# The last feed-forward's layer norm, turns and weight dequantisation moved into the attention before it

### What is the reference?

```python
x = x + L3_xattn(ctx_768, _layernorm(x), mask)      # 2 heads of 64; keys: 77 of the context and 128 latents
x = x + L3_ffn(_layernorm(x))

def L3_ffn(x, w_gate, w_up, w_down):                # int32 weights, 384 hidden features
    wg, wu, wd = (w.astype(x.dtype) * (1.0 / 127.0) for w in (w_gate, w_up, w_down))
    return (silu(x @ wg.T) * (x @ wu.T)) @ wd.T
```

### What was edited?

VectorE takes the statistics of the finished pair n-3 at the end of step n. GpSimd makes rstd and the shift -mean*rstd at the end of its step n, behind the gathers. ScalarE applies them to pair n-4 at the start of its step n, ahead of the exponentials; TensorE turns the pair, and ScalarE copies it into `fold`, from which the feed-forward multiplies. VectorE dequantises both weights at the end of the attention phase. The last feed-forward has no front any more. TensorE's and ScalarE's loops run to step 19.

```diff
+        ffn_in = fold[:, :]
+        plain = xnT[:, 0, 2 * P:4 * P].rearrange("p (t d) -> p t d", t=2)
+        f_shift = sb("f_shift", [P, 2, g3])
...
+                at_least(pe, s.f_xt_sb, m - 5)
...
+            def turn_plain(m):
+
+                pe.wait_ge(s.f_xn, m + 1)
+                at_least(pe, s.f_xt_sb, m)
+                for i in range(g3):
+                    ins = pe.transpose(bank[0][:, (2 + i) * P:(3 + i) * P], plain[:, i, :], ident[:, :])
+                ins.then_inc(s.f_xt_ps, 1)
...
                     turn_input(n + 1, 1 - u)
+                if within(n, 4, N3 + 4):
+                    turn_plain(n - 4)
...
+            def apply_plain(m, u):
+
+                act.wait_ge(s.f_shift, m + 1)
+                at_least(act, s.f_xt_ps, m)
+                for i in range(g3):
+                    ins = nc.scalar.activation(plain[:, i, :], tile(m * g3 + i), ACT.Identity,
+                                               bias=f_shift[:, u, i:i + 1], scale=rstd[:, u, 2 + i:3 + i])
+                ins.then_inc(s.f_xn, 1)
+
+            def copy_plain(m):
+
+                act.wait_ge(s.f_xt_ps, m + 1)
+                nc.scalar.copy(ffn_in[:, ds(m * g3 * P, g3 * P)], bank[0][:, 256:512]).then_inc(s.f_xt_sb, 1)
+
             def step(n, q):
                 u = q % 2
+                if within(n, 4, N3 + 4):
+                    apply_plain(n - 4, u)
                 if within(n, 2, N3 + 2):
                     act.wait_ge(s.shift, n - 1)
...
                     copy_input(n + 1, 1 - u)
+                if within(n, 4, N3 + 4):
+                    copy_plain(n - 4)
...
+            def root_plain(m, u):
+
+                pool.wait_ge(s.f_mv, (m + 1) * g3)
+                at_least(pool, s.f_xn, m - 1)
+                pool.tensor_tensor(ve[:, u, 2:4], mv[:, u, 2:4, 1], epss[:, 0:g3], ALU.add).then_inc(s.f_ve, 1)
+                pool.wait_ge(s.f_ve, m + 1)
+                pool.tensor_tensor(rstd[:, u, 2:4], ve[:, u, 2:4], mhalf[:, 0:g3], ALU.pow).then_inc(s.f_rstd, 1)
+                pool.wait_ge(s.f_rstd, m + 1)
+                pool.tensor_tensor(f_shift[:, u, :], mv[:, u, 2:4, 0], rstd[:, u, 2:4], ALU.mult).then_inc(s.f_l_ps, 1)
+                hold(pool, s.f_l_ps, m + 1)
+                pool.tensor_scalar(f_shift[:, u, :], f_shift[:, u, :], -1.0, None, ALU.mult).then_inc(s.f_shift, 1)
...
                     gather(n + 4, u)
+                if within(n, 3, N3 + 3):
+                    root_plain(n - 3, 1 - u)
...
+            def stats_plain(m, u):
+
+                at_least(dve, s.f_shift, m - 1)
+                hold(dve, s.x, m + 1)
+                for i in range(g3):
+                    dve.bn_stats(bnst[:, u, 2 + i, :], tile(m * g3 + i)).then_inc(s.f_bn, 1)
+                hold(dve, s.f_bn, (m + 1) * g3)
+                for i in range(g3):
+                    dve.bn_aggr(mv[:, u, 2 + i, :], bnst[:, u, 2 + i, :]).then_inc(s.f_mv, 1)
...
                     apply(n + 2, u)
+                if within(n, 3, N3 + 3):
+                    stats_plain(n - 3, 1 - u)
 
             steps(dve, step, N3 + 3, 4, 5)
+            dve.wait_ge(loads.ffn3, 16 * 2)
+            dve.tensor_scalar(w1[:, 0, 0:768], lay3.w1i, 1.0 / 127.0, None, ALU.mult)
+            dve.tensor_scalar(w2[:, 0, 0:3, :], lay3.w2i, 1.0 / 127.0, None, ALU.mult)
             phase_end(dve)
...
-            pe.wait_ge(f.load, 16 * 2)
-
-            front_pe(pe, f)
+            if f.ranks:
+                pe.wait_ge(f.load, 16 * 2)
+                front_pe(pe, f)
...
-                                                xall[:, ds(g * G * P, G * P)], start=True, stop=True)
+                                                (xall if f.ranks else fold)[:, ds(g * G * P, G * P)],
+                                                start=True, stop=True)
...
-            front_act(act, f)
+            if f.ranks:
+                front_act(act, f)
...
-            front_pool(pool, f)
+            if f.ranks:
+                front_pool(pool, f)
...
-            dve.wait_ge(f.load, 16 * 2)
-            if f.layer == 3:
-
-                w1i, w2i = lay3.w1i, lay3.w2i
-                dve.tensor_scalar(w1[:, 0, 0:768], w1i, 1.0 / 127.0, None, ALU.mult)
-                dve.tensor_scalar(w2[:, 0, 0:3, :], w2i, 1.0 / 127.0, None, ALU.mult).then_inc(s.w0, 1)
-
-            front_dve(dve, f)
+            if f.ranks:
+                dve.wait_ge(f.load, 16 * 2)
+                front_dve(dve, f)
```

More of the change, by code:

```diff
@@ L145, in __init__ @@
         self.second_added = self.kt_sb
-        self.bn2, self.mv2, self.ve2, self.rstd2, self.xn2 = self.l_ps, self.lg, self.gt_ps, self.gt_sb, self.bb_ps
+        self.f_bn, self.f_mv, self.f_ve, self.f_rstd, self.f_shift = self.gb, self.gt_ps, self.gt_sb, self.bb_ps, self.bb
+        self.f_xn, self.f_xt_ps, self.f_xt_sb, self.f_l_ps, self.f_lg = self.up_ps, self.act, self.h, self.l_ps, self.lg
         self.vt_ps, self.vt_sb = self.qkv_ps, self.sq
@@ L1136, in step @@
                     ins.then_inc(s.o_ps, 1)
-            steps(pe, step, N3 + 3, 4, 7, by=4)
+            steps(pe, step, N3 + 4, 4, 8, by=4)
             phase_end(pe)
@@ L1150, in copy_input @@
                 act.wait_ge(s.xt_ps, m + 1)
+                at_least(act, s.f_xt_ps, m - 4)
                 at_least(act, s.qkv_ps, m - 1)
@@ L1198, in step @@
                     nc.scalar.copy(oT3, bank[7][:, 0:2 * P]).then_inc(s.o_sb, 1)
-            steps(act, step, N3 + 2, 4, 6, by=4)
+            steps(act, step, N3 + 4, 4, 8, by=4)
             phase_end(act)
@@ L1501, in ffn_pe @@
                 pe.wait_ge(s.lg, NG)
-            pe.wait_ge(s.xall, NG)
+            if f.ranks:
+                pe.wait_ge(s.xall, NG)
             pe.sem_inc(s.y_ps, 2)
             def expert(e, p, i):
-                if f.experts == 1:
-                    pe.wait_ge(s.w0, 1)
-                else:
+                if f.experts > 1:
                     pe.wait_ge((s.w0, s.w1)[p], i * 48 + 48)
```

### What does the profiler show before the change?

The page is one execution under the profiler, slowest core; times in us unless marked ns, Lnnn a source line. Parts: engine busy times, 40 slices in busy tenths (PEclk is TensorE's granted clock), DMA queues, the critical chain, the costliest instruction groups (busy, mean ns, idle before and its releaser), DMA issues.

```text
span 1586.9 us, 26529 instructions
## 1 busy us (share of the span) xinstructions
PE 1296.6 (82%) x7807; PEld 1033.2 (65%) x7808; DVE 875.7 (55%) x2484; ACT 699.2 (44%) x1677; POOL 393.7 (25%) x569
## 2 busy tenths in 40 slices
PE   7999957539979999999986999877229993787488
PEld 6999854327768999999975666556116662565355
DVE  3888866501006777777776366677302233776443
ACT  4666622214426666666652234343003342666331
POOL 1111224730005333333301000022340005664200
PEclk9999956569989999999995699896559997999689
DMA  7200010313310000000003000000031110000001
GB/s 184 111 0 0 1 41 27 114 63 94 113 54 23 13 14 12 12 13 12 12 25 142 2 9 10 1 1 23 20 103 38 41 38 23 16 14 7 1 14 40
DMA packets 56614, 58.59 MB, mean 37 GB/s; under 512 B 12673, under 2 KB 46513, under 8 KB 55409
## 3 DMA queue, kind: packets, MB, share of 16 engines
q1 hardware_dynamic: 50411, 45.26, 9.4%
q0 software_dynamic: 6144, 12.60, 2.7%
HBM read 35.98 MB, written 21.86 MB: 36 GB/s over the span
## 4 chain that ended last, share of the span: by engine, by line
PE 45%; issue 13%; DVE 10%; ACT 4%; POOL 4%; DVEq 1%; DMA 1%; POOLq 1%; ACTq 0%; SPq 0%
PE banks L376 9%; PE banks L1519 5%; PE banks L484 4%; PE banks L499 4%; PE banks L1976 4%; PE banks L1527 3%; POOL slots_x L1698 3%; PE banks L525 2%; PE banks L511 2%; PE banks L1994 2%; DVE sb_X L2107 2%; ACT sb_raw L1165 1%; PE banks L1376 1%; DVE sb_bnst L310 1%; PE banks L1986 1%
## 5 line engine op out<-in xcount | busy, mean ns | idle before, releaser
L376 PE MATMUL banks<-sb_ctxT,sb_fold 96*128 (+1 forms) x1536 | 251.4, 300 | 9.6 <-POOLq L286 9.0
L376 PEld LDWEIGHTS banks<-sb_ctxT,sb_fold 96*128 96x128 f32 x1536 | 218.1, 194 | 10.7 <-POOLq L286 9.1
L484 PE MATMUL banks<-sb_work 128*128 128x128 f32 x960 | 135.9, 278 | 2.0 <-issue 1.8
L318 POOL TENSOR_TENSOR sb_ve<-sb_mv,sb_epss 128x1 f32<-128x1 f32 (+1 forms) x104 | 20.4, 197 | 447.3 <-DVE sb_mv L313 447.2
L580 ACT COPY sb_work<-banks 128x256 f32<-128x256 f32 (+1 forms) x160 | 78.1, 488 | 106.4 <-PE banks L511 103.6
L484 PEld LDWEIGHTS banks<-sb_work 128*128 128x128 f32 x960 | 119.9, 191 | 4.7 <-issue 2.1
L1527 PEld LDWEIGHTS banks<-sb_w,sb_hid 128*128 128x128 f32 x704 | 88.8, 192 | 42.2 <-issue 25.9
L1519 PE MATMUL banks<-sb_xall,sb_w 128*128 (+1 forms) x224 | 111.4, 616 | 2.1 <-DVE sb_X L2080 1.2
L1698 POOL DMA_INDIRECT slots_x<-sb_xall,sb_raw x96 | 92.3, 962 | 83.5 <-DVE sb_raw L1773 29.4
L2107 DVE SCALAR_TENSOR_TENSOR sb_X<-banks,sb_gates,sb_X 128x128 f32 (+1 forms) x256 | 82.4, 349 | 45.7 <-PE banks L1527 29.4
L677 DVE TENSOR_REDUCE sb_top<-banks 128x6 f32<-128x462 f32 (+1 forms) x160 | 85.8, 536 | 38.7 <-PE banks L499 37.4
(11 more groups left out here) (251 smaller groups left out, 2698.4 us busy)
## 6 DMA issues: line engine op xcount, KB each, us to landing
slots_x<-sb_w SPq DMA_DIRECT2D x4, 1024.0 KB, 14.5
sb_w<-in_L_w SPq DMA_DIRECT2D x16, 256.0 KB, 3.0
sb_score<-slots_x SPq DMA_DIRECT2D x16, 256.0 KB, 2.8
slots_y<-sb_silu SPq DMA_DIRECT2D x16, 256.0 KB, 2.3
sb_raw<-in_L_w SPq DMA_DIRECT2D x1, 4096.0 KB, 14.1
sb_score<-slots_x SPq DMA_DIRECT2D x39, 64.0 KB, 1.8
slots_y<-sb_silu SPq DMA_DIRECT2D x39, 64.0 KB, 1.6
sb_fold<-in_L_w SPq DMA_DIRECT2D x1, 2048.0 KB, 18.7
```

Source lines behind the costliest of these rows:

```text
L376: ins = pe.matmul(dst[:, 2 * i * S2:2 * (i + 1) * S2], fold_w[:, (h + i) * P:(h + i + 1) * P], ctxT[:, ds(first_seq * S2, 2 * S2)], start= ...
L484: ins = pe.matmul(bank[7][:, 0:D], probsT[:, i * P:(i + 1) * P], vals[:, i * P:(i + 1) * P], start=(i == 0), stop=(i == a.wide // P - 1))
```

### How fast was the old version?

| what | where in the trace | value |
|---|---|---|
| busy over the span | PE, DVE, ACT, POOL | 82%, 55%, 44%, 25% |
| last attention, 1420 to 1440 | busy of 20 us: PE, DVE, ACT, POOL | 14.43, 14.56, 13.91, 13.68 |
| end of the attention and front, 1500 to 1520 | busy of 20 us: PE, DVE, ACT, POOL | 11.11, 13.44, 8.59, 7.43 |
| granted TensorE clock | 1420 to 1440; 1500 to 1520; 1540 to 1560 | 1.00; 0.50; 1.00 of full speed |
| bn_stats and bn_aggr of one tile | DVE L310, L313 | 281 ns, 161 ns |
| small add of the root | POOL L318 | 197 ns |
| copy of 128 x 128 | ACT L1185 | 299 ns |

### What did the forecast say?

The prediction took a chain of hand-overs, closed into a loop by the new wait, to bound the attention. Its terms summed as 1588 + 68 + 5 - 22.5 = 1638; it predicted 1637 us, range 1612 to 1652.

### What happened to the run time?

Slower: a run takes 3.0% more time than it did.

The changed kernel takes 1637.24 us (median of four runs, 1634.69 to 1639.0), the kernel before 1587.78: a ratio of 1.0303, 95% interval 1.0289 to 1.0318, so 3.0% slower. The profiled execution of the changed kernel has a span of 1633.0 us, 46.1 more than before.

What follows compares the result with a forecast made beforehand.

Steps and rivals of the forecast that it cites:

- no engine was full in the attention: Attention before the change: no engine is full, a chain of hand-overs sets the pace, 9.0 us a pair.
- VectorE's maximum released the exponentials: Attention before the change: ScalarE's exponentials, 1418.71 and then 1427.73 us, are released by VectorE's maximum.
- the front of the feed-forward: Between attention's last add and first multiplications: 25.3 us, of which 2.7 us hand-over stays, giving back about 22.5 us.
- The loop in the nine steps with gathers: Attention: exponentials wait for GpSimd's shift behind the gathers; a pair takes some 14.3 us, 5.3 more, in nine steps.
- statistics on VectorE lead the loop where there are no gathers: Later attention steps: statistics after VectorE's apply lead the chain, about 4 us more in each of five steps.
- The cost of the last pair: End of the attention: the last pair's norm, turn and copy add some 5 us before the phase ends.
- The way to the other side: Attention: GpSimd's shift is ready in time, only the tail's 5 us is paid, about 1571 us; chance of faster 0.07.

### Why was the prediction right, and where its terms were off?

The main cause: the apply of the plain norm was put ahead of the exponentials in ScalarE's list, one step behind the add that finishes a pair, and that closed a loop. Exponentials and squares on ScalarE, their sums on VectorE, GpSimd's step from the root of the queries and keys to its two gathers and the plain norm's root and shift, ScalarE's apply and the next exponentials then follow each other, and a step of the attention takes 14.35 us instead of 8.99. With all the same work, but each pair applied, turned and copied one step later, the step is 9.04 us and the kernel takes 1571.91 us, 1.0% less than before (1588.22) instead of 3.0% more. With the wait kept, but ScalarE's apply and copy and TensorE's turn left out, it still takes 1624.11 us, 36 of the 49 us of loss. So the wait makes the loss; of the work, the apply of 0.8 us counts because it lies in the loop.

The forecast was 1637 us, 1637.24 were measured. That it came so close is in part luck: in the profiled executions the loss is 46.1 us, where the forecast's terms add up to 50.5, and the medians happen to lie 49.5 apart; the runs of the changed kernel spread from 1634.69 to 1639.0 us.

- That no engine was full in the attention and that VectorE's maximum released the exponentials: right, though for the second the waits of the kernel before have it in 11 of the 16 steps only. The later apply runs in ScalarE's idle time ahead of the exponentials and adds 0.05 us to the step.
- That the front of the feed-forward, 25.3 us from the last add to the first multiplication, would go but for the hand-over and the last pair's norm: right. The gap is 5.9 us in the changed kernel, and 5.9 again with the later apply.
- The loop in the nine steps with gathers, forecast at 14.3 us, took 14.35. Its parts: from the exponentials to the end of the gathers of the same step it was 11.75 us in the trace before and 11.77 after (1427.11 to 1438.88); four GpSimd operations forecast at 1.75 us took 1.7 (1438.91 to 1440.60), the apply forecast at 0.7 took 0.8.
- That statistics on VectorE lead the loop where there are no gathers: right. There GpSimd waits for them in the changed kernel, 2.29 us in the fourth of the five steps, and with the root moved ahead of the gathers the steps that have them fell to 12.92 us, and the kernel took 1622.80 us. Its size was off for the last three of five steps. The prediction added 4 us to all five; the trace has 12.84 and 12.73 us in two and 12.0 to 12.1 in three, some 3.2 us over before; there VectorE has no input norm of a later pair to make ahead of the statistics. All fourteen steps together were forecast at 68 us more and took 65.65 more.
- The cost of the last pair, forecast at 5 us beside a hand-over of 2.7, so 7.7: the gap of 5.88 us and a way from the last exponentials to the last add that grew from 10.6 to 12.1 us, so by 1.6, make 7.4.
- Not foreseen: the feed-forward's multiplications took 68.9 us instead of 70.0. With the later apply they took 70.0 again, so it isn't the missing front that does it.
- The way to the other side, GpSimd ahead of ScalarE by enough, with about 1571 us: not in this kernel, as the apply idled up to 4.5 us for the shift. But it is what one more step of distance makes of it, at 1571.91 us.

The Trainium skill, "Perfetto Trace Analysis", section "Optimization Strategy", says that performance may be improved by interleaving regimes that have different busiest engines. In the kernel before that held: over the attention TensorE was the busiest (118.72 of 171.54 us, VectorE 107.07), in the front VectorE (18.45 of 25.32 us, TensorE 8.89). Both outcomes were measured for the same interleaved work: 1571.91 us with the later apply, 1637.24 us with the earlier one.

The same section of the Trainium skill advises finding an engine's gaps and what ends each, and making that dependency start sooner or complete faster. The trace agrees: ScalarE's gap of 4.25 us named GpSimd's shift, and with the shift made sooner, ahead of the gathers, it was 2.41 us. What closed it was to ask for the shift one step later.

### What carries over to other kernels?

Before moving work into a software pipeline, ask in which step, and where in it, each new wait's producer stands: a consumer at the head of a step whose producer is the tail of the step before can close a loop through every engine in between, however small the work. Add up that loop (here 14.35 us against a step of 9.0), and if it is longer than the step, give the pair one more step of distance, which here cost no more than 0.05 us a step. Free time on the engines (30% of ScalarE from 1420 to 1440 us before) says that the work fits, not that it can start in time. Then look at the waits again: with the later apply GpSimd waited 7.4 us in all for VectorE ahead of the queries' and keys' root, where it had waited 31.9, so there is little room left on GpSimd for more.

### What did the runs show of the hardware?

TensorE's granted clock over the attention was 0.73 in the changed kernel, 0.88 before and 0.91 with the later apply. It is a consequence here, as the loop runs through ScalarE, VectorE and GpSimd: the chain that ended last holds no TensorE work from 1346 to 1536 us of the changed kernel.

Less expected was the start of the feed-forward. The changed kernel's first run of multiplications took 12.14 us at a granted clock of 0.87, against 13.38 us at 0.79 before. The changed kernel's window comes first:

```profile
1564.13:1576.28 12.15, 12.14 (x26) 5.47 (x27) 3.36 (x5) 4.16 (x6) 0.00 (x0) 0.87 0.01 1
```

```profile
1516.86:1530.24 13.38, 13.38 (x26) 5.88 (x27) 3.45 (x5) 4.46 (x7) 0.00 (x0) 0.79 0.01 1
```

The clock was 0.50, the lower of its two levels (1.2 GHz), in the gap ahead of both. Why it came back sooner in one of them stays open; it is worth 1.2 us. With the later apply, behind the same gap of 5.88 us, the same run took 13.40 us.
